# Four staging places for expert weights, and row one-hots made five blocks at a time

### What does this kernel compute?

```python
def gnn(feat, W_self, W_neigh, b, src, dst):
    agg = segment_sum(feat[src], dst)          # deg: edges per node
    return feat @ W_self + (agg / max(deg, 1)) @ W_neigh + b

def ffn(x):
    vals, idx = top_k(x @ gate_w + gate_b, 2)  # 16 experts
    w = softmax(vals)
    h = relu(einsum('bsh,ehf->bsef', x, w1) + b1)
    y = x + sum_k w[k] * (einsum('bsef,efh->bseh', h, w2) + b2)[idx[k]]
    return layernorm(y) * gamma + beta

x = x + gnn(layernorm(x), ...)
x = x + ffn(layernorm(x))
```

### What does the change do?

**Staging.** There are four staging places, and they are no longer fixed: piece n is staged where piece n+4 will have its final place (the last ones in the last expert's). A staged piece thus consists of two runs of 256 numbers per partition, and each load writes two runs of 1 KB per partition. A load waits until ScalarE has made the upper half of the piece four before (w_hi). Because the early places are still in use by the prologue, the first four loads wait for the loop's opening, and pieces are used in iterations 1 to 21 (three each to iteration 19, then one and two).

**Row tables.** For blocks 0 to 22 `place_rows` stops after the place has been summed up (`posf`). After blocks 4, 9, 14, 19 and 22 VectorE makes the one-hots of the whole set with one comparison (`row_set`); ScalarE multiplies them with the node's number into `row_tok` and in place with the block's number in `row_blk` (`scale_rows`, at the end of an iteration). Blocks 23 and 24 keep the old way. FBT, the width of the skipped fallback, becomes 5.

```diff
-FBT = 17
+FBT = 5
...
+STAGES = 4
...
+ROW_SETS = [(0, 5), (5, 10), (10, 15), (15, 20), (20, 23)]
+SET_AT = {hi: c for c, (_, hi) in enumerate(ROW_SETS)}
...
-        stage = [w2_f[:, LASTW + v * PIECE:LASTW + (v + 1) * PIECE] for v in range(2)]
+
+        def piece_place(n):
+
+            e, c = divmod(n, 4)
+            w = W1 if c < 2 else W2
+            return w[:, e, :, :, :].rearrange("p a k f -> p a (k f)")[:, :, (c % 2) * PIECE:(c % 2 + 1) * PIECE]
+
+        def stage_of(n):
+
+            later = n + STAGES
+            if later >= NPIECE + 2:
+                later = NPIECE + n % 2
+            if later >= NPIECE:
+                later += 2
+            return piece_place(later).bitcast(f32)
...
             e, c = divmod(n, 4)
-            w, t, scale = (W1, w1, WS1) if c < 2 else (W2, w2, WS2)
-            hl = w[:, e, :, :, :].rearrange("p a k f -> p a (k f)")[:, :, (c % 2) * PIECE:(c % 2 + 1) * PIECE]
+            t, scale = (w1, WS1) if c < 2 else (w2, WS2)
             if c < 2:
-                there = t[e, c * P:(c + 1) * P, :]
-                here = stage[n % 2]
+                there = t[e, c * P:(c + 1) * P, :].rearrange("p (a f) -> p a f", a=2)
             else:
                 there = t[e, (c - 2) * 2 * P:(c - 1) * 2 * P, :].rearrange("(c p) d -> p c d", p=P)
-                here = stage[n % 2].rearrange("p (c d) -> p c d", d=D)
-            return hl, scale, there, here
+            place = piece_place(n)
+            hi, lo = [place[:, a, :].rearrange("p (c d) -> p c d", c=2) for a in range(2)]
+            return hi, lo, scale, there, stage_of(n)
...
-            n = SLOTS * i + r
-            return n if n < NPIECE else None
+            if i < 1 or i > 21:
+                return None
+            if i == 20:
+                return NPIECE - 3 if r == 0 else None
+            if i == 21:
+                return NPIECE - 3 + r if r > 0 else None
+            return SLOTS * (i - 1) + r
...
-                if n >= 2:
+                _, _, _, there, here = weight_piece(n)
+                if n >= STAGES:
+                    sp.wait_ge(w_hi, n - STAGES + 1)
+                if n + STAGES >= NPIECE + 2:
                     sp.wait_ge(w_lo, n - 1)
-                sp.dma_start(here, there).then_inc(w_loaded[n % 2], DMA)
...
+                sp.dma_start(here, there).then_inc(w_loaded[n % STAGES], DMA)
+
+            def next_load(i, r):
+
+                n = STAGES + SLOTS * (i - 1) + r
+                if i == 21 and r < 2:
+                    return NPIECE - 2 + r
+                return n if n < NPIECE - 2 else None
+
+            sp.wait_ge(loop_open, 1)
+            for n in range(STAGES):
+                weight_load(n)
+            for i in range(1, NB):
+                weight_load(next_load(i, 0))
+                weight_load(next_load(i, 1))
+                xx_store(i - 1)
+                weight_load(next_load(i, 2))
+                xh_store(i - 1)
...
+            def scale_rows(c):
+
+                lo, hi = ROW_SETS[c]
+                act.wait_ge(rows_hot, c + 1)
+                for k in range(2):
+                    ins = a.activation(row_tok[:, lo:hi, k, :], row_blk[:, lo:hi, k, :], ACT.Copy, scale=tok2[:, k:k + 1])
+                ins.then_inc(rows_scaled, 1)
+                act.wait_ge(rows_scaled, 2 * c + 1)
+                for b in range(lo, hi):
+                    rb = row_blk[:, b, :, :]
+                    ins = a.activation(rb, rb, ACT.Copy, scale=float(b + 1))
+                ins.then_inc(rows_scaled, 1)
...
+                hi, _, scale, _, stage = weight_piece(n)
+                act.wait_ge(w_loaded[n % STAGES], DMA * (n // STAGES + 1))
+                if n >= STAGES:
+                    act.wait_ge(w_lo, n - STAGES + 1)
+                a.activation(hi, stage, ACT.Copy, scale=scale).then_inc(w_hi, 1)
...
+                if i - 1 in SET_AT:
+                    scale_rows(SET_AT[i - 1])
...
-            pe.wait_ge(cols_made, NB + 1)
+            pe.wait_ge(cols_made, 3)
+            pe.wait_ge(rows_scaled, 2 * len(ROW_SETS))
...
+                hi, lo, scale, _, stage = weight_piece(n)
                 dve.wait_ge(w_hi, n + 1)
-                v.scalar_tensor_tensor(hl[:, 1, :], stage[n % 2], scale, hl[:, 0, :], ALU.mult, ALU.subtract).then_inc(w_lo, 1)
+                v.scalar_tensor_tensor(lo, stage, scale, hi, ALU.mult, ALU.subtract).then_inc(w_lo, 1)
...
+                if not is_late(j):
+                    link(v.tensor_reduce(posf[:, j:j + 1, :].rearrange("p b k -> p (b k)"), picked[:, :, :], AX.X, ALU.add))
+                    return
                 link(v.tensor_reduce(pos2[:, :], picked[:, :, :], AX.X, ALU.add))
-                dve.wait_ge(cols_made, j + 1)
+                dve.wait_ge(cols_made, j - NB + 3)
...
+            def row_set(c):
+
+                bs = slice(*ROW_SETS[c])
+                n = bs.stop - bs.start
+                link(v.tensor_copy(places[:, bs, :], posf[:, bs, :]))
+                link(v.tensor_scalar(rowi[:, 0:n, :], places[:, bs, :], P - 1, None, ALU.bitwise_and))
+                link(v.tensor_copy(posf[:, bs, :], rowi[:, 0:n, :]))
+                v.tensor_tensor(row_blk[:, bs, :, :], iota16[0:BT, :].unsqueeze(1).unsqueeze(1).to_broadcast([BT, n, 2, P]),
+                                posf[:, bs, :].unsqueeze(3).to_broadcast([BT, n, 2, P]), ALU.is_equal).then_inc(rows_hot, 1)
...
+                if i - 1 in SET_AT:
+                    row_set(SET_AT[i - 1])
```

More of the change, by code:

```diff
@@ L89, in build @@
         table = sb("table", [P, P, QT], f16)
+        posf = sb("posf", [BT, NB, 2])
         oh2 = sb("oh2", [BT, NB, 2 * NEXP], f16)[:, :, :]
@@ L210, in build @@
         picked = part(2 * NEXP)[0:BT, :].rearrange("p (k e) -> p k e", e=NEXP)
+        rowi = picked.rearrange("p k e -> p (k e)")[:, 0:10].bitcast(i32).rearrange("p (b k) -> p b k", k=2)
         idx2, pos2, row2 = [part(2)[0:BT, :] for _ in range(3)]
@@ L375, in build @@
         agg_done = sem("agg_done")
-        w_loaded = [sem(f"w_loaded{v}") for v in range(2)]
+        w_loaded = [sem(f"w_loaded{v}") for v in range(STAGES)]
         w_hi = sem("w_hi")
@@ L419, in build @@
         pos_made = sem("pos_made")
+        rows_hot = sem("rows_hot")
+        rows_scaled = sem("rows_scaled")
         counted = sem("counted")
@@ L549, in weight_load @@
             def weight_load(n):
-                if n is None:
+                if n is None or n >= NPIECE:
                     return
-                _, _, there, here = weight_piece(n)
-                if n >= 2:
+                _, _, _, there, here = weight_piece(n)
+                if n >= STAGES:
+                    sp.wait_ge(w_hi, n - STAGES + 1)
+                if n + STAGES >= NPIECE + 2:
                     sp.wait_ge(w_lo, n - 1)
-                sp.dma_start(here, there).then_inc(w_loaded[n % 2], DMA)
[L558 to L565, removed]
+                sp.dma_start(here, there).then_inc(w_loaded[n % STAGES], DMA)
[13 more added lines that the diff above has]
+                xh_store(i - 1)
             sp.wait_ge(agg_done, NB)
@@ L833, in weight_high @@
                     return
-                hl, scale, _, _ = weight_piece(n)
-                act.wait_ge(w_loaded[n % 2], DMA * (n // 2 + 1))
-                a.activation(hl[:, 0, :], stage[n % 2], ACT.Copy, scale=scale).then_inc(w_hi, 1)
+                hi, _, scale, _, stage = weight_piece(n)
[3 more added lines that the diff above has]
+                a.activation(hi, stage, ACT.Copy, scale=scale).then_inc(w_hi, 1)
             act.wait_ge(cleared, 3)
```

### What did one profiled run look like?

One profiled execution on the slowest core, in us unless ns is written; L12 is line 12 of the kernel. 1 busy time (PEld: TensorE's weight loads), 2 busy tenths in 40 slices (PEclk: granted clock), 3 DMA queues, 4 the chain that ended last, 5 costly groups with the idle time before them and its releaser, 6 DMA issues.

```text
span 779.5 us, 14732 instructions
## 1 busy us (share of the span) xinstructions
PE 571.9 (73%) x5135; PEld 459.7 (59%) x5135; DVE 502.7 (64%) x1422; ACT 365.8 (47%) x894; POOL 284.7 (37%) x456
## 2 busy tenths in 40 slices
PE   1869877676777677766678773788888888888760
PEld 0435566555566555555557663677777777777650
DVE  4676666667667656766767779656555555565585
ACT  2436544333344333433334321567666666667522
POOL 4711022112132112221113210665666667554264
PEclk9989888788688878879869895899999999999995
DMA  9200121122212212112210020325222222223798
GB/s 217 56 1 1 28 68 55 55 74 75 67 54 61 68 55 88 54 55 74 79 36 18 24 63 32 105 70 148 70 70 76 76 68 68 69 53 77 178 196 125
DMA packets 41239, 56.69 MB, mean 73 GB/s; under 512 B 5347, under 2 KB 30171, under 8 KB 41166
## 3 DMA queue, kind: packets, MB, share of 16 engines
q1 hardware_dynamic: 30896, 36.73, 17.3%
q0 software_dynamic: 9440, 18.28, 9.3%
q10 hardware_dynamic: 830, 0.74, 0.4%
HBM read 39.73 MB, written 17.99 MB: 74 GB/s over the span
## 4 chain that ended last, share of the span: by engine, by line
PE 35%; DVE 19%; DMA 15%; ACT 10%; issue 7%; another core or an unknown queue 6%; POOL 4%; SPq 1%; DVEq 1%; ACTq 0%; POOLq 0%
DMA W<-in_L_ffn_w 11%; PE PS L1111 6%; PE PS L1027 6%; PE PS L1028 6%; PE PS L1015 5%; PE PS L1123 5%; PE PS L965 3%; ACT arena L881 2%; DVE W L1331 2%; ACT W L836 2%; DVE W L1315 2%; POOL arena L710 2%; DMA W<-z_tab 2%; DMA arena<-xh_tab,tok_of 1%
## 5 line engine op out<-in xcount | busy, mean ns | idle before, releaser
L1027 PE MATMUL PS<-arena,AGG 125*128 125x257 f16 x625 | 182.4, 319 | 0.1
L1028 PE MATMUL PS<-arena,AGG 125*128 125x256 f16 x625 | 179.6, 314 | 0.0
L804 ACT ACTIVATE AGG<-PS 128x500 f16<-128x500 f32 (+1 forms) x175 | 91.4, 540 | 89.2 <-PE PS L1015 88.9
L1111 PE MATMUL PS<-arena,AGG 128*128 128x128 f16 x1536 | 102.8, 221 | 23.0 <-DVE AGG L1504 13.7
L1015 PE MATMUL PS<-W 128*128 128x125 f16 x416 | 76.2, 291 | 56.8 <-DVE W L1315 56.4
L1111 PEld LDWEIGHTS PS<-arena,AGG 128*128 128x128 f16 x1536 | 89.2, 98 | 30.5 <-DVE AGG L1504 16.9
L1123 PE MATMUL PS<-AGG,arena 128*128 128x256 f16 x768 | 98.2, 273 | 6.0 <-issue 5.7
L836 ACT ACTIVATE W<-W 128x512 f16<-128x512 f32 x60 | 37.6, 627 | 133.5 <-DMA W<-in_L_ffn_w 133.5
L692 POOL DMA_INDIRECT z_tab<-arena,meta_of x64 | 74.6, 1166 | 70.1 <-ACT arena L897 55.7
L701 POOL TENSOR_SCALAR arena<-arena 125x1 f32<-125x1 f32 x23 | 8.0, 349 | 251.6 <-DVE arena L1346 251.6
L1517 DVE TENSOR_TENSOR arena<-arena 128x512 f16<-128x512 f32 x64 | 44.1, 691 | 84.4 <-ACT arena L890 83.2
(11 more groups left out here) (243 smaller groups left out, 946.4 us busy)
## 6 DMA issues: line engine op xcount, KB each, us to landing
W<-in_L_ffn_w SPq DMA_DIRECT2D x60, 256.0 KB
xh_tab<-arena SPq DMA_DIRECT2D x25, 125.0 KB
out<-arena SPq DMA_DIRECT2D x24, 125.0 KB
W<-z_tab SPq DMA_DIRECT2D x2, 1344.0 KB
W<-z_tab SPq DMA_DIRECT2D x2, 896.0 KB
W<-in_x SPq DMA_DIRECT2D x2, 672.0 KB
AGG<-out SPq DMA_DIRECT2D x2, 672.0 KB
out<-W POOLq DMA_DIRECT2D x2, 672.0 KB, 6.9
```

What stands on the lines that cost most here:

```text
L804: a.activation(AT[j % 2][:, :, QT * GD * s:QT * GD * s + n * GD].rearrange("p h (g l) -> p h g l", l=GD), p_A[(BQ * j + s) % 4][:, 0:n * B ...
L1027: t.matmul(p_agg[j % 2], AT[j % 2][0:BT, h, :], HW[0:BT, h, D:HS - 1], start=(h == 0), stop=False)
L1028: ins = t.matmul(p_agg[j % 2][:, 0:D], AT[j % 2][0:BT, h, :], HW[0:BT, h, 0:D], start=False, stop=(h == NB - 1))
L1111: ins = t.matmul(p_h[s % 2][:, c * P:(c + 1) * P], w1e[:, s % 2, wa, k, c * P:(c + 1) * P], xT[:, s % 2, xa, k, :], start=(y == 0), stop=( ...
```

### How fast was the old version?

| what | us |
|---|---|
| median of 3 runs (780.86 to 784.25) | 781.57 |
| the profiled execution | 781.5 |
| its span (first to last instruction) | 779.5 |
| PE busy in the span | 571.9 (73%) |
| DVE busy | 502.7 (64%) |
| ACT busy | 365.8 (47%) |
| POOL busy | 284.7 (37%) |

### Did it help?

Faster: a run takes 8.1% less time than it did.

The changed kernel takes **719.67 us** (median of 4 runs, 716.24 to 722.18); before, beside it, 782.91 (780.86 to 784.81). The ratio is 0.919, 95% interval 0.9138 to 0.9241. The profiled execution took 722.18 us with a span of 720.4; against that of before (781.5) the gain is 59.3 us, where 47.4 were forecast.

The account below looks back on a forecast made before the run. Bound by waits, chiefly for weight pieces: iterations 1 to 19 were to fall from 308.4 to 260.2 us (248.9 + 5.3 + 6.0), gain 48.2 less 0.8, so 781.5 becomes 734 us; range 714 to 757.

Parts of the forecast that it names:

- The wait for pieces goes: Loop iterations 1 to 19: ScalarE's 133.5 us of waits for weight pieces were taken as gone.
- Its cause: Weight loads: with two places each waits for VectorE's half of the piece two before, leaving its 3.55 us open.
- The fifth rival: SyncE queue: loads still late behind its stores, so only the row work counts; 778 us, chance 0.03.
- A plain iteration of 11.93 us at full clock: Aggregation loop: weightless iteration of 11.63 us plus a net 0.3 for weight work less row work.
- the stalls: Plain iteration: TensorE waits about 0.75 us after the first VectorE half, 0.1 to 0.5 after the second.
- The 0.6: Place routine: removing row work lets the batch TensorE waits for arrive in time, gaining about 0.6 us per iteration.
- The clock term: Loop: mean weightless iteration 12.83 us at grant 0.89 against 11.63 at full clock, making a weighted iteration 13.1.
- fourth rival: Loop mostly at the lower clock level, grant 0.70, iteration 17.0 us; 808 us, chance 0.02.
- Sets: Iterations 6, 11, 16 and 21: comparison 1.5 us, TensorE stall 2.0 us, ScalarE scaling 3.7 us per set.
- Seventh batch: Every fourth iteration: an extra one-hot batch behind the third half costs 1.05 us, in five of the nineteen.
- Scaling at no price: Iteration end: 3.7 us of ScalarE scaling per set costs nothing, covered by ScalarE's idle time and TensorE's four accumulators.
- Iterations 20 to 23: Late loop: three pieces (+0.4) and one set (+2.0), less the small stall (4 x 0.4): +0.8 us in all.

Follow-up runs that it names:

- e12: Kernel before with only the weight-piece loads moved two pieces earlier in SyncE's queue; two places and old row work kept; ratio 0.9537.
- e8: Changed kernel, four staging places kept, but each load at its old place in SyncE's queue; 788.66 us, ratio 1.0044 to the kernel before.
- e1: Changed kernel with its row tables undone, so staging alone with the old row work; 751.78 us, ratio 0.9565 to the kernel before.
- e6: Changed kernel with 14 unread constant products added in TensorE's gap at the end of iterations 2 to 23; 710.37 us, ratio 0.906 to before.
- e4: Changed kernel with ScalarE's scaling of row_blk done three times in place; 725.57 us, ratio 0.9261 to the kernel before.
- e10: Changed kernel with one-hots and weight halves reordered, set comparison at iteration's end and 14 constant products in TensorE's gap; 713.3 us, ratio 0.9067 to before.

### Why was the prediction right, and where not?

The forecast of 734 us lies 14 us above the measured median, which is within the range; the gain was larger than forecast by 12 us in the profiled execution.

- **The wait for pieces goes: right.** 133.5 us to none. **Its cause: wrong.** The step of the prediction that failed is "With two places, a load must wait for VectorE's second half of the piece two before it, and so starts late". e12 keeps that wait and the two places, and has no late load; e8 drops both and has them all. What held a load was the store ahead of it in SyncE's queue, waiting for its row block. The trace of before had it already. The load of the earlier trace rows, at 371.71, needed VectorE's half of the piece two before, and that ended at 363.75 + 0.69 = 364.44; it left right behind a store, whose rows VectorE's L1355 had made by 371.37:

```profile
363.75 0.69 DVE L1331 SCALAR_TENSOR_TENSOR W<-W 128x512 f16<-128x512 f32 x1 [1.03 <-ACT W L836]
...
370.95 0.42 DVE L1355 TENSOR_TENSOR arena<-arena 125x256 f16<-125x256 f32 x1
...
371.40 0.27 SPq L547 DMA_DIRECT2D xh_tab<-arena  x1
```

All 37 loads that ScalarE waited for in that trace left so, behind a store and 4.8 to 8.3 us after their place was free. The fifth rival named this queue, but as a danger to the change; it was the cause in the kernel before. That the wait went is luck, in so far as the forecast put it down to the four places: the change also moves the loads, and that did it.
- **A plain iteration of 11.93 us at full clock: right**, 11.95 measured, but by luck, from two errors that cancel. The weight halves with the old row work in place cost more than reckoned: 13.46 - 11.74 = 1.7 us (e1 against iteration 21 of before, counted as the iterations here), where the stalls were put at 0.75 and 0.1 to 0.5. And the row work's removal gave 1.5 us (e1 against the change), not 0.6. The 0.6 counted the one late batch, while VectorE has 1.3 us less to do per iteration (10.59 to 9.28 us busy) and the loop got no less than that.
- **The clock term: mis-sized**, the largest miss. The forecast took the difference of 12.83 and 11.63, 1.2 us per iteration, for the price of the lower level; its fourth rival says "An iteration loses half of the time that it spends there". The grant came as assumed, 0.89, but filling the gap gave back 9.5 us in 19 iterations, 0.5 each. What else made iterations 20 and 22 of before longer is not settled.
- **Sets: their parts right, their sum not.** Comparison 1.5 forecast, 1.49 measured; scaling 3.7 us of work forecast, 2 x 0.819 + 5 x 0.404 = 3.66 measured; stall 2.0 forecast, 2.03 at full clock, in the one set that ran there (iteration 6 with the gap filled). But in the change iterations 6 and 16 were longer than 12.28, the mean of the twelve plain ones, by 4.1 and 3.3 us, at a grant of 0.80. Iteration 6 took 16.37 us there and 14.29 at a grant of 1.00: what the stall costs beside itself is a stretch at the lower level.
- **Seventh batch: right**, 1.05 forecast, 13.0 - 11.95 at full clock.
- **Scaling at no price: right, narrowly** (e6, iterations 7, 12 and 17; e4). In the prediction the Trainium skill's rule for multiplications (page "ScalarE: Activation LUTs", section "Rules for kernel authors") spoke against it. The runs show that the scaling on ScalarE costs those iterations nothing. No run has the multiplication alone on VectorE, so the rule itself is not tested.
- **Iterations 20 to 23: +0.8 forecast, -1.3 measured. Behind the loop: 0 forecast, +0.7**, less than this stretch varies among executions. The reason that the prediction gave there, that faster row work "only waits for" the logits, is not what happened: the profile shows no idle time of VectorE before them, and its last row work ended as they came (463.61 + 0.51 = 464.12):

```profile
463.55 0.53 DVE L1401 TENSOR_SCALAR AGG<-iota,arena 125x128 f16<-125x128 f16 x2
```

With the change the fifth set stands in that place and ends just so.

With the sizes as measured the sum is 19 x 12.28 + 15.9 for the seventh batches and sets = 249.2 us: the plain iterations came 0.8 us lower than the 13.1 forecast (15.6 us in all), the extras 4.6 higher than 11.3.

### What carries over to other kernels?

When a load is late, look at what stands ahead of it in its queue before adding buffers: one store that waits for its data held every load behind it, and moving the loads earlier in the queue gave the whole gain of new staging. Work saved on an engine that others wait for was worth nothing here while a transfer set the pace and nearly its full length afterwards, so test parts together as well as alone. Two errors can cancel in a right number, so check the terms, not only the sum.

### What did the hardware show that was not expected?

- TensorE's lower clock level cost little in this loop. A grant of 0.89 over 249.2 us is 22% of it at 1.2 GHz, 55 us; with the gap filled 0.99, 5 us. The 50 us are worth the 9.5 us measured, a fifth of their length. And 14 products whose result nobody reads, in a gap that TensorE spent waiting, made the kernel faster.
- GpSimd's operations on one number per partition stretch beside some of VectorE's. Two lines in the run with the filled gap (ns: lowest, median and longest of 18), then in the reordered one:

```profile
L738 POOL TENSOR_TENSOR arena<-rstds x18: 194/194/196, 113.2 to 328.2; 125x1 f32<-125x1 f32 x18
L739 POOL TENSOR_TENSOR arena<-arena x18: 191/192/192, 113.4 to 328.5; 125x1 f32<-125x1 f32 x18
```

```profile
L738 POOL TENSOR_TENSOR arena<-rstds x18: 195/751/752, 112.9 to 325.8; 125x1 f32<-125x1 f32 x18
L739 POOL TENSOR_TENSOR arena<-arena x18: 192/520/523, 113.7 to 326.6; 125x1 f32<-125x1 f32 x18
```

In the timeline of e10 above L738 ends at 251.76 and L739 at 252.36, each just behind the end of a VectorE operation with two operands in SBUF (251.71 and 252.32). The Trainium skill, page "SBUF — State Buffer", section "SBUF: two separate sides", says that such an operation and a GpSimd operation that reads SBUF exclude each other for the whole instruction, whichever starts first. The trace agrees in these two lines: 17 of the 18 are stretched in each, and each of these ends 0.05 to 0.06 us behind such an operation. It is the likely reason why the reordering moved the wait; no run took the overlap away alone.
